# One ring of ten tiles for W1 and W2, a lag of two chunks in FFN2, and the norm's bf16 written directly

**Trace summary.** The page is one execution under the profiler, slowest core; times in us unless marked ns, Lnnn a source line. Parts: engine busy times, 40 slices in busy tenths (PEclk is TensorE's granted clock), DMA queues, the critical chain, the costliest instruction groups (busy, mean ns, idle before and its releaser), DMA issues.

```text
span 3105.8 us, 44742 instructions; the slowest of 8 cores (3079.9 to 3105.8 us)
## 1 busy us (share of the span) xinstructions
PE 2935.0 (95%) x14656; PEld 1151.5 (37%) x14656; DVE 1095.4 (35%) x1372; ACT 2215.0 (71%) x2237; POOL 594.8 (19%) x885
## 2 busy tenths in 40 slices
PE   5999999999999999999999999999999999999887
PEld 2444333333333333333333333333333333333342
DVE  2433333253225322532234322532253323422441
ACT  3323777878877887788887878788878888788520
POOL 0000000121231112211222123212321122112333
PEclk9999999999999999999999999999999999999999
DMA  8626975333563446343653356334633465336346
GB/s 264 237 102 149 154 142 122 126 119 126 164 219 118 135 144 218 125 143 111 194 183 126 133 175 218 121 127 132 219 129 134 137 204 176 122 98 202 129 132 207
DMA packets 108716, 482.71 MB, mean 155 GB/s; under 512 B 17872, under 2 KB 25168, under 8 KB 89680
## 3 DMA queue, kind: packets, MB, share of 16 engines
q0 software_dynamic: 67600, 240.21, 27.9%
q1 hardware_dynamic: 40896, 239.64, 21.3%
HBM read 453.60 MB, written 61.87 MB: 166 GB/s over the span
## 4 chain that ended last, share of the span: by engine, by line
PE 82%; DMA 7%; issue 4%; DVE 4%; ACT 3%; POOL 0%; DVEq 0%; ACTq 0%; POOLq 0%; SPq 0%
PE ps_od L317 28%; PE ps_s L296 16%; PE pf L374 14%; PE pf L393 11%; DMA w_sb<-w_scr 5%; PE ps_s L228 3%; PE pf L277 3%; PE pf L343 3%; ACT es_sb L449 2%; PE pf L242 2%; PE ps_od L242 2%; DMA xst<-xt 1%; DVE h_sb L613 1%; DVE dd_sb L582 1%; DMA xst<-wq 1%
## 5 line engine op out<-in xcount | busy, mean ns | idle before, releaser
L449 ACT ACTIVATE es_sb<-ps_s 128x1024 bf16<-128x1024 f32 x2048 | 1981.4, 1021 | 482.3 <-PE ps_s L296 480.2
L317 PE MATMUL ps_od<-es_sb,v_sb 128*128 128x512 bf16 x4096 | 1066.2, 383 | 11.2 <-DVE raw_sb L575 9.2
L296 PE MATMUL ps_s<-q_sb,k_sb 64*128 64x512 bf16 x4096 | 632.1, 382 | 36.3 <-ACT es_sb L449 23.9
L393 PE MATMUL pf<-w_sb,hT_sb 128*128 128x512 bf16 x2048 | 521.9, 381 | 35.4 <-DMA w_sb<-w_scr 33.3
L317 PEld LDWEIGHTS ps_od<-es_sb,v_sb 128*128 128x128 bf16 x4096 | 316.4, 97 | 515.8 <-issue 276.5
L374 PE MATMUL pf<-h1T_sb,w_sb 128*128 128x512 bf16 x2048 | 500.5, 380 | 2.1 <-DMA w_sb<-w_scr 1.1
L860 POOL DMA_DIRECT2D w_sb<-w_scr x512 | 274.8, 538 | 772.3 <-PE pf L393 750.1
L296 PEld LDWEIGHTS ps_s<-q_sb,k_sb 64*128 64x128 bf16 x4096 | 217.7, 92 | 547.6 <-issue 473.3
L679 DVE TENSOR_SCALAR hT_sb<-pf,b_pp 128x512 bf16<-128x512 f32 x256 | 190.2, 743 | 618.1 <-PE pf L374 618.1
L393 PEld LDWEIGHTS pf<-w_sb,hT_sb 128*128 128x128 bf16 x2048 | 196.6, 98 | 300.1 <-issue 79.9
L575 DVE COPY raw_sb<-ps_od 128x512 f32<-128x512 f32 x64 | 44.2, 691 | 716.4 <-PE ps_od L317 716.4
(11 more groups left out here) (62 smaller groups left out, 1117.6 us busy)
## 6 DMA issues: line engine op xcount, KB each, us to landing
w_sb<-w_scr POOLq DMA_DIRECT2D x768, 256.0 KB, 3.6
v_sb<-v_scr SPq DMA_DIRECT2D x64, 1536.0 KB, 7.7
k_sb<-k_scr SPq DMA_DIRECT2D x56, 1024.0 KB, 10.5
xst<-xt SPq DMA_DIRECT2D x8, 2048.0 KB, 11.2
w_scr<-w POOLq DMA_DIRECT2D x32, 512.0 KB, 9.1
h_sb<-x SPq DMA_DIRECT2D x32, 512.0 KB, 14.7
y<-h_sb SPq DMA_DIRECT2D x32, 512.0 KB, 3.4
v_scr<-vst POOLq DMA_DIRECT2D x8, 1536.0 KB, 6.3
```

The costliest lines, as they stand in the source:

```text
L296: m = e.matmul(ps_s[g % 2][:, hh * 512:(hh + 1) * 512], k_sb[p % 2][hh * 64:(hh + 1) * 64, kc * 128:(kc + 1) * 128], q_sb[hh * 64:(hh + 1) ...
L317: m = e.matmul(ps_od[hh][:], v_sb[b][:, v0:v0 + 128], es_sb[g % NES][:, hh * 512:(hh + 1) * 512], start=(kc == 0), stop=(kc == 31))
L393: m = e.matmul(pf[gi % 2][:], hT_sb[:, t0:t0 + 128], w2_sb[n % NW2][:, (hc % 2) * 512:(hc % 2 + 1) * 512], start=(hc == 0), stop=(hc == NH ...
L449: e.activation(es_sb[g % NES][:], ps_s[g % 2][:], AF.Exp, scale=SCALE).then_inc(act_exp, 1)
```

**Old kernel.**

| what | value |
|---|---|
| median of 3 runs (lowest to highest) | 3110.68 us (3108.7 to 3117.54) |
| profiled execution: time, and span of its slowest core (6) | 3107.3 us, 3105.8 us |
| spans of the 8 cores | 3079.9 to 3105.8 us |
| busy, share of the span: PE, ACT, DVE, POOL | 95%, 71%, 35%, 19% |
| granted TensorE clock, mean of core 6 | 0.992 |
| DMA: bytes, mean rate | 482.71 MB, 155 GB/s |

**Computes.**

```python
q, k, v = heads(x @ Wq + bq), heads(x @ Wk + bk), heads(x @ Wv + bv)
prob = softmax(einsum('bhid,bhjd->bhij', k, q) * scale, axis=-2)
out  = einsum('bhis,bhid->bhsd', prob, v)
x = layernorm(x + concat(out) @ Wo + bo)
x = layernorm(x + gelu(x @ w1 + b1) @ w2 + b2)      # exact gelu
```

**Modification.** W1 and W2 share one ring of ten tiles, loaded in the order of use (32 chunks of W1, then 64 of W2). `LAG` falls from 4 to 2. The two steps without filler move from 18 and 19 to 16 and 17. VectorE's first layer norm writes only the bf16 tile that is transposed; GpSimd computes the float32 residual from `h_sb` anew and adds b2. On VectorE, the norms of row tiles 2 and 3 now come each right behind the copy of transposed tile 0 and 1.

```diff
...
 NDS = 16
 ND = NQ * NP * NDS
 NES = 8
-NW1 = 4
-NW2 = 6
+NW = 10
+NWB = 96
 VW = 32 * 192
-LAG = 4
+LAG = 2
 EPS = 1e-5
 SCALE = 0.125
 
 
 
 U_T, U_F1, U_F2, U_END = 64, 80, 336, 592
-QUOTA = [4] * 18 + [0, 0] + [4] * 50 + [64, 4, 4, 30] + [4] * 53 + [6]
+QUOTA = [4] * 16 + [0, 0] + [4] * 52 + [64, 4, 4, 30] + [4] * 53 + [6]
 L_GELU = (70, 73)
 START = 4
 KG = 7 * 8
...
                 m.then_inc(pe_fill, 1)
             for hc in range(NHC):
                 gi = G_F1 + hc
-                n = NHC * pq + hc
+                n = NWB * pq + hc
                 for cc in range(8):
                     while l < due(U_F1 + hc * 8 + cc + 1):
                         yield
                         l += 1
                     if cc == 0:
                         pe_bank(e, base + gi)
-                        e.wait_ge(ld_w1[n % NW1], 16 * (n // NW1 + 1))
+                        e.wait_ge(ld_w[n % NW], 16 * (n // NW + 1))
                         if hc == 0:
                             e.wait_ge(dve_fill, base + G_F1)
-                    m = e.matmul(pf[gi % 2][:], w1_sb[n % NW1][:, cc * 128:(cc + 1) * 128],
+                    m = e.matmul(pf[gi % 2][:], w_sb[n % NW][:, cc * 128:(cc + 1) * 128],
                                  h1T_sb[:, cc * 512:(cc + 1) * 512],
                                  start=(cc == 0), stop=(cc == 7))
                 m.then_inc(pe_fill, 1)
...
                         yield
                         l += 1
                     gi = G_F2 + 2 * q4 + ab
-                    n = (4 * pq + q4) * 16 + hc // 2
+                    n = NWB * pq + NHC + q4 * 16 + hc // 2
                     if hc == 0:
                         pe_bank(e, base + gi)
                     if ab == 0 and hc % 2 == 0:
-                        e.wait_ge(ld_w2[n % NW2], 16 * (n // NW2 + 1))
+                        e.wait_ge(ld_w[n % NW], 16 * (n // NW + 1))
                     if q4 == 0 and ab == 0 and hc in (0, 24):
                         e.wait_ge(act_gelu, 2 * pq + 1 + hc // 24)
                     t0 = hc * 512 + (2 * tp + ab) * 128
                     m = e.matmul(pf[gi % 2][:], hT_sb[:, t0:t0 + 128],
-                                 w2_sb[n % NW2][:, (hc % 2) * 512:(hc % 2 + 1) * 512],
+                                 w_sb[n % NW][:, (hc % 2) * 512:(hc % 2 + 1) * 512],
                                  start=(hc == 0), stop=(hc == NHC - 1))
                     if hc == NHC - 1:
                         m.then_inc(pe_fill, 1)
...
             c = which * 4 + tt
             h = h_sb[pq % 2][tt]
             e.wait_ge(act_rs, 4 * pq + 2 * which + tt // 2 + 1)
-            m = e.tensor_scalar(h[:], h[:], mv_sb[:, 2 * c:2 * c + 1], rs_sb[:, c:c + 1],
-                                ALU.subtract, ALU.mult)
-            if which:
-                m.then_inc(dve_y, 1)
-                return
-            m.then_inc(dve_ap, 1)
-            if tt >= 2:
+            if which == 0 and tt >= 2:
                 e.wait_ge(pe_fill, group_base(pq) + G_T + tt - 1)
-            e.wait_ge(dve_ap, 4 * pq + tt + 1)
-            e.tensor_copy(h1b_sb[tt % 2][:], h[:]).then_inc(dve_h1b, 1)
+            dst, signal = (h, dve_y) if which else (h1b_sb[tt % 2], dve_h1b)
+            e.tensor_scalar(dst[:], h[:], mv_sb[:, 2 * c:2 * c + 1], rs_sb[:, c:c + 1],
+                            ALU.subtract, ALU.mult).then_inc(signal, 1)
 
         def dve_transposed(e, pq, tt):
             gi = G_T + tt
...
                     yield
                     l += 1
                     dve_apply(e, pq, 0, 1)
-            for tt in range(2):
+            for tt in range(4):
                 while l < due(U_T + 4 * tt + 4):
                     yield
                     l += 1
                 dve_transposed(e, pq, tt)
-            while l < due(U_T + 8) + 1:
-                yield
-                l += 1
-            dve_apply(e, pq, 0, 2)
-            dve_apply(e, pq, 0, 3)
-            for tt in range(2, 4):
-                while l < due(U_T + 4 * tt + 4):
-                    yield
-                    l += 1
-                dve_transposed(e, pq, tt)
+                if tt < 2:
+                    dve_apply(e, pq, 0, tt + 2)
             for hc in range(NHC):
                 gi = G_F1 + hc
                 while l < due(U_F1 + 8 * hc + 8):
...
+        def gp_load_w(e, n):
+
+            if n >= NW:
+
+                pq, c = (n - NW) // NWB, (n - NW) % NWB
+                q4, i = (c - NHC) // 16, (c - NHC) % 16
+                if c < NHC:
+                    e.wait_ge(pe_fill, group_base(pq) + G_F1 + c + 1)
+                elif i == 15:
+                    e.wait_ge(pe_fill, group_base(pq) + G_F2 + 2 * q4 + 2)
                 else:
+                    e.wait_ge(pe_w2, 15 * (4 * pq + q4) + i + 1)
+            c = n % NWB
+            if c < NHC:
+                src = w1s_d[c * 128:(c + 1) * 128, :]
+            else:
+                row = (((c - NHC) // 16) % 2) * 16 + (c - NHC) % 16
+                src = w2s_d[row * 128:(row + 1) * 128, :]
+            e.dma_start(w_sb[n % NW][:], src).then_inc(ld_w[n % NW], 16)
+
+        def load_due(c):
+
+            if c < NW:
+                return 0
+            c -= NW
+            if c < NHC:
+                return due(U_F1 + 8 * c + 8)
+            q4, i = (c - NHC) // 16, (c - NHC) % 16
+            return due(U_F2 + 64 * q4 + F2_SEQ.index((1, 2 * i + 1)) + 1)
 
         def gp_add_bo(e, pq, tt):
             e.wait_ge(ld_h[pq % 2], 64 * (pq // 2 + 1))
             h = h_sb[pq % 2][tt]
             e.tensor_tensor(h[:], h[:], bo_bc[:], ALU.add).then_inc(gp_bo, 1)
 
-        def gp_add_b2(e, pq, tt):
+        def gp_residual(e, pq, tt):
+
             h = h_sb[pq % 2][tt]
+            n = 4 * pq + tt + 1
+
+            e.wait_ge(dve_h1b, n)
+            e.tensor_scalar(h[:], h[:], mv_sb[:, 2 * tt:2 * tt + 1], rs_sb[:, tt:tt + 1],
+                            ALU.subtract, ALU.mult).then_inc(gp_h1, 1)
+            e.wait_ge(gp_h1, n)
             e.tensor_tensor(h[:], h[:], b2_bc[:], ALU.add).then_inc(gp_b2, 1)
 
         def gp_post(e, pq):
+            loads = 0
+            for l in range(len(QUOTA)):
+                while loads < NWB and load_due(loads) <= l:
+                    gp_load_w(e, NWB * pq + loads)
+                    loads += 1
+
+                for tt in range(4):
+                    if l == due(U_F1) + 1 + 2 * tt:
+                        gp_residual(e, pq, tt)
                 yield
 
         def gp_program(e):
             gp_stage_a(e)
```

More of the change, by code:

```diff
@@ L141, in build @@
         dve_st, dve_agg, act_ln, act_rs = sem("dve_st"), sem("dve_agg"), sem("act_ln"), sem("act_rs")
-        dve_ap, dve_h1b, dve_y = sem("dve_ap"), sem("dve_h1b"), sem("dve_y")
-        ld_w1 = [sem(f"ld_w1_{i}") for i in range(NW1)]
-        ld_w2 = [sem(f"ld_w2_{i}") for i in range(NW2)]
+        dve_h1b, gp_h1, dve_y = sem("dve_h1b"), sem("gp_h1"), sem("dve_y")
+        ld_w = [sem(f"ld_w{i}") for i in range(NW)]
         pe_w2, act_gelu = sem("pe_w2"), sem("act_gelu")
@@ L178, in build @@
         k_sb = [SB(f"k_sb{i}", [128, S], BF16) for i in range(2)]
-        w2_sb = [SB(f"w2_sb{i}", [128, 1024], BF16) for i in range(NW2)]
+        w_lo = [SB(f"w_sb{i}", [128, 1024], BF16) for i in range(6)]
         raw_sb = [SB(f"raw_sb{i}", [128, 512], F32) for i in range(2)]
@@ L190, in build @@
         hT_sb = SB("hT_sb", [128, NHC * 512], BF16)
-        w1_sb = [SB(f"w1_sb{i}", [128, 1024], BF16) for i in range(NW1)]
+        w_sb = w_lo + [SB(f"w_sb{i}", [128, 1024], BF16) for i in range(6, NW)]
         ps_s = [PS("ps_s0", [128, 1024], F32), PS("ps_s1", [128, 1024], F32)]
@@ L840, in gp_cast @@
             e.dma_start(dst[r0:r0 + 256, :], src[r0:r0 + 256, :]).then_inc(signal, 16)
[L842 to L856, removed]
-                else:
-                    e.wait_ge(pe_w2, 15 * q4 + c + 1)
-            row = ((n // 16) % 2) * 16 + n % 16
-            e.dma_start(w2_sb[n % NW2][:], w2s_d[row * 128:(row + 1) * 128, :]).then_inc(ld_w2[n % NW2], 16)
+        def gp_load_w(e, n):
[6 more added lines that the diff above has]
+                    e.wait_ge(pe_fill, group_base(pq) + G_F2 + 2 * q4 + 2)
+                else:
+                    e.wait_ge(pe_w2, 15 * (4 * pq + q4) + i + 1)
[14 more added lines that the diff above has]
+            return due(U_F2 + 64 * q4 + F2_SEQ.index((1, 2 * i + 1)) + 1)
         def gp_add_bo(e, pq, tt):
@@ L865, in gp_add_bo @@
             e.tensor_tensor(h[:], h[:], bo_bc[:], ALU.add).then_inc(gp_bo, 1)
-        def gp_add_b2(e, pq, tt):
+        def gp_residual(e, pq, tt):
             h = h_sb[pq % 2][tt]
-            e.wait_ge(dve_h1b, 4 * pq + tt + 1)
+            n = 4 * pq + tt + 1
[3 more added lines that the diff above has]
+            e.wait_ge(gp_h1, n)
             e.tensor_tensor(h[:], h[:], b2_bc[:], ALU.add).then_inc(gp_b2, 1)
         def gp_post(e, pq):
[L873 to L877, removed]
-                yield
```

(3 more changed lines are left out.)

**After the run.** The kernel now needs 2.7% less time.

The changed kernel takes 3039.91 us (median of four runs, the lowest 3032.12 us) against 3114.11 us for the kernel before, now over four runs; the ratio is 0.9734 (95% interval 0.9692 to 0.9776).

The account below looks back on a forecast made before the run. TensorE was taken to set the pace in the merged stretches, busy 95% of the span, so its idle time counts. 28 + 22 - 5 = 45 us gained gives 3066 us, 8 times in 10 between 3045 and 3092 us.

Parts of the forecast that it names:

- The two terms of gain: TensorE's idle time: 28 us from FFN2's wait for weights, 22 us from the waits at the transposes.
- This term was put at 28 us: FFN2's 33.3 us weight wait: nearly all removed in the merged blocks, most in the tail; 28 us gained.
- The prediction's count: FFN2's weights: a freed tile is wanted 34 matmuls later with ten tiles and lag two, 14 before.
- The other step that failed: Before the transposes: two steps without filler now follow the last projection bank, so VectorE catches up; part of 31 us.
- Its 1.244 us for a cast: VectorE before the transposes: it loses 32 casts of 1.244 us each.
- This term was put at 22 us: Transposes' waits for undrained banks and the bf16 copy: 22 of 31 us gained; rstd may wait about 1 us a block.
- What was taken off: Losses of 5 us: about 3 at FFN2's bank changes in the tail, about 2 from GpSimd's pass ahead of weight loads.
- the strongest counter-case of the prediction: FFN1's loads held by four GpSimd passes, some 5 us per block, and rstd stalls: 3125 us; slower overall had chance 0.05.

**Why the prediction was right in direction and too small.**

The forecast was 45 us of gain, from 3111 to 3066 us; the measured gain is 74 us by the medians and 68 us between the two profiled executions. The direction and the two places were right: TensorE's waits for FFN2's weights and its waits at the transposes. The two terms of gain were too small, by 12 and 13 us, and the reason given for the second was wrong.

**The main cause: FFN2 no longer waits for weights.** This term was put at 28 us and gave 40: 25 us in the merged blocks, 15 in the tail. It was sized as 33.3 us of idle time in front of FFN2's matmuls, less a rest that would stay in the tail. That step failed: almost nothing stayed (0.4 us), and idle time is less than what a wait costs. A matmul of 512 columns took 379 ns from start to end in the trace (the middle of the three durations below; the profile models these ends), but in an unhindered run one starts every 216 ns:

```profile
L393 PE MATMUL pf<-w_sb,hT_sb x2048: 376/379/634, 787.8 to 3096.7; 128*128 128x512 bf16 x187
```

So the engine still counts as busy for the first 163 ns of each wait. In the tail of the kernel before, FFN2's starts were 77.4 us apart from first to last, where 255 times 0.216 us are 55.1 us: 22.3 us were lost, and the idle rows of that stretch show 14.3 us in 26 waits (13.1 for weights and 1.2 for drains). Of the 8.0 us between, 26 times 163 ns are 4.2; stops too short to count as a wait are 2.1; and the granted clock, at 1.2 GHz for 3.4 us of the stretch, is 1.6. After, the starts were 62.6 us apart. The Trainium skill, Perfetto Trace Analysis, in the note at its head, says that matmul busy time is a bad measure because matmuls are pipelined; these numbers agree.

Which part of the change did it differs by place. In the merged blocks either part is enough: with the lag put back to four and the ring kept, a block took 324.4 us, and with the two rings put back and the lag of two kept, 324.9 us, against 332.5 before and 324.4 changed. The prediction's count, 34 matmuls between freeing and need where 14 were, was right but took both parts as needed. In the tail the ten tiles are needed: with two rings and the lag of two FFN2 took 73.1 us there, 5 us less than before, with one ring 62.9. There the ring alone would have done better: with it and the lag of four FFN2 took 60.9 us.

**The transposes: the right wait, the wrong reason.** The other step that failed reads that the two empty steps stand between the last projection bank and the first transpose, "so VectorE catches up there". With the empty steps put back to their old place the kernel took 3034.33 us, no more than the changed one, and the stretch of a block from step 13 to 22, from the projection's end to FFN1's first units, stayed at 23.1 us. Nor did the place help a late VectorE: with the casts in and only the first addition beside them, that stretch took 25.1 us with the empty steps at their old place and 25.3 us at the new one. With both additions beside it the place alone was not tried. VectorE was late because GpSimd's additions of b2 blocked it, and for a smaller part because of its casts. In the kernel before a norm of 0.79 us took 1.93 us beside one addition, and a copy of 0.42 us took 2.46 us beside the next, 3.2 us in all. With three of the four additions moved behind FFN1's start in the kernel before, the copy took 0.42 us again and the stretch fell from 27.5 to 25.1 us. In the changed kernel with the casts back, holding the first addition too took it from 25.3 to 24.1 us, and leaving out the casts from 24.1 to 23.1 us. That is 3.6 us of blocking and 1.0 us of casts; the direct measurement of the whole is 4.4 us a block. The prediction read the addition's 2.5 us from its row and saw it only as a load on GpSimd; it never asked what VectorE did at that time. Its 1.244 us for a cast hid the same thing, being a mean: the casts of the kernel before took 694 ns in the median and up to 2657 ns beside an addition:

```profile
L622 DVE CAST h1b_sb<-h_sb x32: 693/694/2657, 632.2 to 2956.4; 128x1024 bf16<-128x1024 f32 x32
```

This term was put at 22 us, since I held back 9 us for the norm's reciprocal deviation (rstd), which would make ScalarE wait in the empty steps. No such wait appeared: TensorE's wait for exponentials was 23.9 us before and 26.0 us after, and ScalarE's own waits for the statistics in the merged blocks, one a block and 18.2 us in all before, were gone. It gave 35 us, 31 in the merged blocks and 4 in the tail. Three things lie beyond the 31.0 us of idle time that I had read. A wait of 9.2 us of the value matmuls for VectorE's copy of their bank, at step 13, fell to 3.7 us, and the prediction had left it out. Its source was the cast, which stands just ahead of that copy: with the casts in and every addition held until FFN1 it was 9.2 us again. The pipelining hides a part of each wait here too. And TensorE's granted clock fell to 1.2 GHz for 3.4 us or more at 39 places of the merged blocks before, over eight cores, 33 of them at steps 17 and 18, just behind the wait of the transposes; with the change it fell at none. In a stretch of 7 us on one core, with such a place in it, the mean granted clock was 0.76 (core 0, then the next 7 us):

```profile
961.00:968.00 7.00, 4.59 (x23) 1.37 (x21) 6.53 (x11) 3.81 (x6) 0.31 (x1) 0.76 0.00 0
968.00:975.00 7.00, 6.16 (x43) 2.77 (x42) 4.30 (x4) 6.38 (x7) 6.30 (x5) 1.00 0.07 8
```

(The columns are PE, PEld, DVE, ACT and POOL busy, then the granted clock.) The clock's part is small. Of the 56 stretches from step 13 to 22 (seven blocks on eight cores), the 33 with such a fall took 27.7 us on the mean and the 23 without 27.2 us, so of the 4.4 us a block some 0.3 us are the clock's.

**What was taken off came true, a little larger.** The prediction took 5 us for later drains at FFN2's bank changes and for weight loads behind GpSimd's new pass. The first cost 3.7 us more than before (4.9 against 1.2), the second 4.6 us on the slowest core (2.1 to 4.6 us on the eight), once, in the tail's FFN1. PE and then GpSimd in the changed kernel, where ten tiles are used up and the next loads stand behind three residuals:

```profile
2930.82 4.42 PE L373 MATMUL pf<-h1T_sb,w_sb 128*128 128x512 bf16 x10 [4.63 <-DMA w_sb<-w_scr]
```

```profile
2920.37 3.78 POOL L869 TENSOR_SCALAR h_sb<-h_sb,mv_sb,rs_sb 128x1024 f32<-128x1024 f32 x1
2924.30 2.35 POOL L872 TENSOR_TENSOR h_sb<-h_sb,b_bc 128x1024 f32<-128x1024 f32 x1
2926.58 5.36 POOL L846 DMA_DIRECT2D w_sb<-w_scr  x10
```

GpSimd issues ten loads in a row after the fourth residual, which had held them up. With the four tiles for W1 of before it costs 12 us more: with two rings put back, FFN1 in the tail took 73.8 us, against 61.9, a part of it at the lower granted clock. So the strongest counter-case of the prediction, the passes that run the ring dry, is real, but in the tail alone and for one wait; in the merged blocks, where FFN1 takes two steps of some 2.4 us for a chunk, it never happened.

**What to carry to other kernels.**

When an engine is late, look at the durations of single instructions first: one that takes two to six times its usual time, beside work of another engine, is a reason that no sum of busy times shows, and a mean hides it (694 ns in the median against 1244 here). A position in a program's step order moves an instruction of another engine only if something ahead of it in that engine's queue waits; otherwise it runs as soon as its own semaphore lets it (the addition put at step 22 still ran at step 13). And the idle rows of a pipelined TensorE are a lower bound: add the time between a matmul's next possible start and its end for each wait (0.163 us here).

**What the runs showed of the hardware.**

GpSimd's addition of two tiles in SBUF (128x1024, float32, 2.34 to 2.79 us) kept VectorE's norm, copy and cast of a float32 tile, each with a single input in SBUF, from ending until it was over. Its pass with one input tile, 3.78 us long, did not, where they began inside it. In the changed kernel GpSimd's residual runs beside the same two copies and a norm that now writes bf16 (GpSimd, then VectorE):

```profile
960.88 3.78 POOL L869 TENSOR_SCALAR h_sb<-h_sb,mv_sb,rs_sb 128x1024 f32<-128x1024 f32 x1 [30.24 <-DVE h1b_sb L615]
964.80 2.35 POOL L872 TENSOR_TENSOR h_sb<-h_sb,b_bc 128x1024 f32<-128x1024 f32 x1
```

```profile
961.81 0.80 DVE L615 TENSOR_SCALAR h1b_sb<-h_sb,mv_sb,rs_sb 128x1024 bf16<-128x1024 f32 x1
962.64 0.42 DVE L580 COPY dd_sb<-raw_sb 64x512 f32<-64x512 f32 x1
963.10 0.42 DVE L581 COPY dd_sb<-raw_sb 64x512 f32<-64x512 f32 x1
963.62 1.75 DVE L584 RECIPROCAL dd_sb<-dd_sb 128x256 f32<-128x256 f32 x1
```

All three take their usual time beside the pass, in each of the seven blocks on all eight cores, and the addition comes late enough to meet the reciprocal, which takes its usual 1.75 us. So part of what the change won was won because GpSimd's new pass pushed the addition back by 3.8 us. The additions still block VectorE where nothing waits for it, beside FFN1, and there the pass is not free of it either (VectorE, then GpSimd):

```profile
997.86 2.55 DVE L580 COPY dd_sb<-raw_sb 64x512 f32<-64x512 f32 x1
1000.44 1.74 DVE L581 COPY dd_sb<-raw_sb 64x512 f32<-64x512 f32 x1
```

```profile
997.77 2.35 POOL L872 TENSOR_TENSOR h_sb<-h_sb,b_bc 128x1024 f32<-128x1024 f32 x1
1000.06 0.59 POOL L846 DMA_DIRECT2D w_sb<-w_scr  x1
1000.71 3.78 POOL L869 TENSOR_SCALAR h_sb<-h_sb,mv_sb,rs_sb 128x1024 f32<-128x1024 f32 x1
```

The second copy begins beside the issue of a load, is still under way when the pass begins, and takes 1.74 instead of 0.42 us. This recurs in every block; whether the issue or the pass's start held it is not shown.

The Trainium skill, SBUF — State Buffer, section "Who interferes with whom", says that VectorE's copies, casts and `tensor_scalar` can take a port pair that GpSimd uses too, and that whichever issues second blocks until the first is done. For the additions the trace agrees (0.42 to 2.46 us); for instructions that begin inside GpSimd's one-input pass it does not (0.80 us for the norm and 0.42 us for each copy), and the measurement decides.
